# Feed-forward, product and mixture stages joined into one program per engine

**Profile.** How to read it: one execution, slowest core, us unless ns; L and a number is a source line. 1 busy time by engine, 2 the same in 40 slices (tenths; PEclk the granted TensorE clock), 3 DMA queues, 4 the chain that set the end, 5 groups by cost and what they waited for, 6 DMA issues and landing times. The chain is left out here.

```text
span 1377.0 us, 24227 instructions
## 1 busy us (share of the span) xinstructions
PE 1143.9 (83%) x5826; PEld 736.8 (54%) x5836; DVE 1065.5 (77%) x4667; ACT 787.6 (57%) x1519; POOL 883.7 (64%) x967
## 2 busy tenths in 40 slices
PE   5767775179999970999999999999958886399998
PEld 4323333145555530777777777777724443155555
DVE  5667566257777756899999999999857786599996
ACT  2765552023444321899999999999813332234443
POOL 3157776677777102999999999999822223756540
PEclk9676655579999995899999999999979999599999
DMA  8999992301000000000000000000000001212110
GB/s 327 377 394 359 373 369 72 70 2 14 11 11 9 12 21 4 1 1 0 0 0 0 0 0 0 0 0 0 1 32 15 15 15 39 57 41 57 40 47 16
DMA packets 37331, 96.46 MB, mean 70 GB/s; under 512 B 20706, under 2 KB 26895, under 8 KB 32786
## 3 DMA queue, kind: packets, MB, share of 16 engines
q1 hardware_dynamic: 14862, 80.45, 14.9%
q0 software_dynamic: 12288, 13.10, 4.7%
q10 hardware_dynamic: 10116, 2.16, 0.9%
HBM read 89.14 MB, written 6.54 MB: 69 GB/s over the span
## 5 line engine op out<-in xcount | busy, mean ns | idle before, releaser
L1780 PE MATMUL ffn_bank_z<-ffn_wc,ffn_turned 128*128 128x128 f32 x1920 | 279.4, 289 | 0.0
L1780 PEld LDWEIGHTS ffn_bank_z<-ffn_wc,ffn_turned 128*128 128x128 f32 x1920 | 233.6, 192 | 54.8 <-issue 54.8
L1746 POOL TENSOR_TENSOR ffn_rstd<-ffn_moments,minus_half 128x4 f32<-128x4 f32 x240 | 241.5, 1006 | 24.1 <-DVE ffn_moments L1728 19.2
L1719 DVE BATCH_NORM_STATS2 ffn_stats<-ffn_silu 128x6 f32<-128x128 f32 x960 | 199.3, 270 | 1.1 <-ACT ffn_silu L1685 1.1
L1753 POOL TENSOR_TENSOR ffn_scaled<-ffn_silu,ffn_rstd 128x384 f32<-128x384 f32 x240 | 198.6, 828 | 0.0
L1707 DVE SCALAR_TENSOR_TENSOR ffn_blend<-ffn_tanh,ffn_bank_z 128x512 f32<-128x512 f32 x232 | 159.5, 687 | 24.1 <-ACT ffn_tanh L1679 7.1
L1769 PE MATMUL ffn_bank_t<-ident,ffn_scaled 128*128 128x128 f32 x960 | 145.5, 275 | 25.7 <-POOL ffn_scaled L1753 25.7
L1685 ACT ACTIVATE ffn_silu<-ffn_blend 128x512 f32<-128x512 f32 x240 | 151.2, 630 | 0.0
L317 ACT ACTIVATE signs<-adj_rows 128x4096 bf16<-128x4096 f32 x32 | 115.3, 3616 | 62.2 <-DMA adj_rows<-in_adj 62.2
L767 POOL DMA_INDIRECT g<-t_rows,idx x96 | 92.7, 965 | 86.8 <-DVE idx L422 49.1
L1690 ACT ACTIVATE ffn_turned<-ffn_bank_t 128x512 f32<-128x512 f32 x240 | 143.2, 597 | 8.6 <-PE ffn_bank_t L1769 7.8
(11 more groups left out here) (334 smaller groups left out, 1911.7 us busy)
## 6 DMA issues: line engine op xcount, KB each, us to landing
adj_rows<-in_adj SPq DMA_DIRECT2D x32, 2048.0 KB, 14.3
x<-in_x SPq DMA_DIRECT2D x2, 1024.0 KB, 6.8
own_h<-t_rows SPq DMA_DIRECT2D x16, 128.0 KB, 2.2
y_rows<-y SPq DMA_DIRECT2D x4, 512.0 KB, 2.6
out<-x SPq DMA_DIRECT2D x8, 256.0 KB, 2.0
g<-t_rows,idx POOLq DMA_INDIRECT x96, 7.5
val<-in_adj,value_idx POOLq DMA_INDIRECT x96, 4.7
eg<-e_rows,idx POOLq DMA_INDIRECT x96, 2.5
```

Of the source, the lines that this page charges most:

```text
L1719: ins = nc.vector.bn_stats(stats[j % 2][:, q, 0:6], act_out[j % QUADS][:, q, :])
L1746: nc.gpsimd.tensor_tensor(rstd[j % 4][:, :], moments[j % 4][:, :, 1], k.minus_half[:, 0:QUAD], ALU.pow).then_inc(s_rstd, 1)
L1780: mm = nc.tensor.matmul(out, turned_sb[j % 2][:, q * C:(q + 1) * C], k.ffn_wc[:, :], start=False, stop=(q == QUAD - 1))
```

**Starting point.**

| | us |
|---|---|
| median of 3 runs | 1377.45 (1377.37 to 1379.84) |
| the profiled execution | 1378.69 |
| its span | 1377.0 |
| last DVE instruction of the dense attention ends | 510.92 |
| first feed-forward item (ACT tanh) | 544.56 |
| last TensorE result of the feed-forward added, ends | 1000.33 |
| GpSimd's power of all 32 tiles, starts and takes | 1008.04, 5.43 |
| first transposes of the product stage | 1016.13 |
| last rows of y sent to DRAM | 1163.48 |
| first gather of y's rows | 1167.26 |
| split of the expert bias on DVE, starts | 1173.61 |

**Reference program.**

```python
def step(h, _):                                   # L0_ffn, 30 times
    h = h + 0.01 * jnp.tanh(h)
    h = h * jax.nn.sigmoid(h)
    h = _layernorm(h, ln_w, ln_b)
    h = jnp.einsum('bsc,dc->bsd', h, W) + b
...
node = h @ W1                                     # L1_gnn, K = 16
hw = jnp.einsum('nc,kcf->nkf', h, W2)
x = jnp.einsum('nk,nkf->nf', node, hw)
x = adj @ x
x = jax.nn.relu(x + node @ b)
...
for e in range(E):                                # L1_ffn, top 2 of 8
    h = jax.nn.gelu(tokens @ w1[e] + b1[e], approximate=False)
    out = out + combine[:, e:e + 1] * (h @ w2[e] + b2[e])
...
x = x + _L0_gnn_ref(...); x = x + _L0_ffn_ref(...)
x = x + _L1_gnn_ref(...); x = x + _L1_ffn_ref(...)
```

**Change tried.** The five blocks become two: the weights of the feed-forward and of the products with the first layer norm, and one block in which every engine runs the feed-forward, the products and the mixture one behind the other, held only by semaphores. All eight PSUM banks are shared by the stages. The feed-forward's weights are loaded in the attention stage, the products' weights in the weights block, the experts' weights at the start of the long block. The adds at the feed-forward's end are taken together with the next layer norm's statistics, in pairs of quads. The product loop is unrolled, the transposes of the next quad stand inside the present one, the zeroing of the gather buffer is gone, and y is stored by quads. The first mixture quad is summed tile by tile, with a semaphore for each tile's gathers. Without the changed indentation, in its core:

```diff
         def _(sp):
-            for to, of in ((wt, "ffn_wt"), (ln_w, "ln_w"), (ln_b, "ln_b"), (b_row, "ffn_b")):
-                sp.dma_start(to[:, :], d[of]).then_inc(w_in, 16)
+            sp.dma_start(k.poly_w1[:, 0:KPOLY], d["w1"]).then_inc(poly_in, 16)
+            sp.dma_start(w1t[:, :], d["w1t"]).then_inc(poly_in, 16)
+            sp.dma_start(bk[:, :], d["bk"]).then_inc(poly_in, 16)
+            sp.dma_start(k.poly_w2[:, :, :], d["w2"]).then_inc(k.poly_loaded, 16)
...
             normalise(k, dve_, k.x, k.f0, rsd)
+            dve_.wait_ge(poly_made, 1)
+            nc.vector.tensor_copy(k.poly_w1[:, KPOLY:], bank_p[:, 0:C])
...
+    def add(dve_, g):
+        dve_.wait_ge(s_z, ITEMS - QUADS + g + 1)
+        xg = k.x[:, g * QUAD:(g + 1) * QUAD, :]
+        nc.vector.tensor_tensor(xg, xg, bank_z[g % 4][:, :].rearrange("p (q c) -> p q c", q=QUAD),
+                                ALU.add).then_inc(s_blend, 1)
+        dve_.wait_ge(s_blend, ITEMS + g + 1)
...
+    def gpsimd(pool):
+        for i in range(QUADS // 2):
+            pool.wait_ge(ready, i + 1)
+            ts = slice(i * PAIR, (i + 1) * PAIR)
+            nc.gpsimd.tensor_tensor(k.rstd[:, ts], k.var[:, ts], k.minus_half[:, ts], ALU.pow).then_inc(rsd, 1)
+        for t in range(TILES):
...
-                    nc.vector.tensor_copy(slots[:, bass.ts(t, SLOTS_SHARE)], zeros[:, :])
...
+        for g in range(QUADS):
+            add(dve_, g)
+            tile_stats(k, k.x, slice(g * QUAD, (g + 1) * QUAD))
+            if g % 2 == 1:
+                layer_moments(k, dve_, link, ready, slice((g - 1) * QUAD, (g + 1) * QUAD))
+            if g == 4 or g == 6:
+                norm(g // 2 - 2)
+        for t in range(TILES):
+            b, q = t % 2, t // QUAD
+            if t % QUAD == 0 and 1 <= q < QUADS - 1:
+                norm(q + 1)
+            dve_.wait_ge(seeded, t + 1)
...
+                if t == 0:
+                    added(pe, QUADS - 4 + n)
+                elif n == 0:
+                    pe.wait_ge(seeded, t)
                 else:
-                    pe.wait_ge(summed, t * STEPS + 4 * n)
+                    pe.wait_ge(summed, STEPS * (t - 1) + 4 * n)
                 nc.tensor.matmul(bank_w[n][:, :], lhs, k.poly_w2[:, 4 * n:4 * n + 4, :], start=True,
                                  stop=True).then_inc(wide, 1)
+            if j == 2 and q + 1 < QUADS:
+                turn(q + 1)
...
+        y_made.stored_all(pool)
+        for j in range(QUAD):
+            for s in (2, 0, 1):
+                gather(nc, k.yg[:, 0, j, s, :], k.y_all, k.idx[:, j, s:s + 1]).then_inc(first_in[j], 16)
+        for g in range(1, QUADS):
...
+        def first_tiles(link):
...
+            for j in range(QUAD):
+                zj, xj = k.z[:, j, :], k.x[:, j, :]
+                dve_.wait_ge(first_in[j], 16 * CHUNKS)
+                for s in range(2):
+                    dve_.wait_ge(rounds, QUAD if s == 0 else QUAD + 2 * j + 1)
+                    add(j, k.yg[:, 0, j, s, :], k.val[:, j, s:s + 1])
+                dve_.wait_ge(rounds, QUAD + 2 * j + 2)
+                dve_.wait_ge(edged, j + 1)
+                link(nc.vector.tensor_tensor(zj, zj, bank_2[j][:, 0:C], ALU.add))
+                link(nc.vector.scalar_tensor_tensor(xj, zj, 0.0, xj, ALU.max, ALU.add))
+                ins = nc.vector.bn_stats(stats[:, j, :], xj)
+            link(ins)
...
+        @block.vector
+        def _(dve_):
+            rows.vector(dve_)
+            products.vector(dve_)
+            mixes.vector(dve_)
```

More of the change, by code:

```diff
@@ L10 @@
+from collections import namedtuple
 from contextlib import ExitStack, contextmanager
@@ L58 @@
 ITERS = 30
+Stage = namedtuple("Stage", "sync scalar vector gpsimd tensor")
 class Core:
@@ L148, in layer_stats, with tile_stats, layer_moments @@
 def layer_stats(k, eng, link, x, ready, ts=slice(0, TILES)):
+    tile_stats(k, x, ts)
+    layer_moments(k, eng, link, ready, ts)
+def tile_stats(k, x, ts):
+    for t in range(ts.start, ts.stop):
+        ins = k.nc.vector.bn_stats(k.stats[:, t, :], x[:, t, :])
+    ins.then_inc(k.stats_s, 1)
+    k.stats_n += 1
+def layer_moments(k, eng, link, ready, ts):
     nc = k.nc
@@ L152, in layer_stats @@
     mean, var = k.mean[:, ts], k.var[:, ts]
[L153 to L156, removed]
     eng.wait_ge(k.stats_s, k.stats_n)
@@ L1093, in _ @@
             t1 = k.t1_dram.rearrange("(p t) c -> p t c", t=TILES)
+            wt, ln_w, ln_b, b_row = k.ffn_in
+            for to, of in ((wt, "ffn_wt"), (ln_w, "ln_w"), (ln_b, "ln_b"), (b_row, "ffn_b")):
+                sp.dma_start(to[:, :], d[of]).then_inc(k.ffn_loaded, 16)
             for m in range(PAIRS):
@@ L1571, in _ @@
             nc.tensor.matmul(bank_b[:, 0:C], k.ones[0:1, 0:3], b_row[:, :], start=False, stop=True).then_inc(averaged, 1)
+            pe.wait_ge(poly_in, 16 * 3)
+            nc.tensor.matmul(bank_p[:, 0:C], w1t[:, :], bk[:, :], start=True, stop=True).then_inc(poly_made, 1)
         @block.gpsimd
@@ L1601, in normalise, with feed_forward @@
                                   ALU.subtract, ALU.mult)
-def feed_forward(k):
+def feed_forward(k, st, banks):
     nc = k.nc
[L1613 to L1731, removed]
-            for g in range(QUADS):
-                dve_.wait_ge(s_z, ITEMS - QUADS + g + 1)
-                xg = k.x[:, g * QUAD:(g + 1) * QUAD, :]
-                nc.vector.tensor_tensor(xg, xg, bank_z[g % 4][:, :].rearrange("p (q c) -> p q c", q=QUAD),
-                                        ALU.add).then_inc(s_blend, 1)
-        @block.gpsimd
-        def _(pool):
-            def do_rstd(j, base):
-                wait(pool, s_var, j, base, 1)
-                wait(pool, s_scaled, j, base, -3)
-                wait(pool, s_own_scaled, j, base, -3)
-                nc.gpsimd.tensor_tensor(rstd[j % 4][:, :], moments[j % 4][:, :, 1], k.minus_half[:, 0:QUAD],
-                                        ALU.pow).then_inc(s_rstd, 1)
-            def do_scale(j, base):
-                wait(pool, s_rstd, j, base, 1)
-                wait(pool, s_turn, j, base, 1 - QUADS)
-                n = QUAD - 1
-                nc.gpsimd.tensor_tensor(scaled[j % QUADS][:, 0:n, :], act_out[j % QUADS][:, 0:n, :],
-                                        rstd[j % 4][:, 0:n].rearrange("p (q o) -> p q o", o=1).broadcast_to([P, n, C]),
-                                        ALU.mult).then_inc(s_scaled, 1)
-            schedule(pool, [(do_rstd, T_RSTD), (do_scale, T_SCALE)])
-        @block.tensor
-        def _(pe):
-            bias = k.ffn_bias[:, :].rearrange("p (o c) -> p o c", o=1).broadcast_to([3, QUAD, C])
-            def do_turn(j, base):
-                wait(pe, s_scaled, j, base, 1)
-                wait(pe, s_own_scaled, j, base, 1)
-                wait(pe, s_copy, j, base, -3)
-                for q in range(QUAD):
-                    mm = nc.tensor.transpose(bank_t[j % 4][:, q * C:(q + 1) * C], scaled[j % QUADS][:, q, :],
-                                             k.ident[:, :])
-                mm.then_inc(s_turn, 1)
-            def do_product(j, base):
-                wait(pe, s_copy, j, base, 1)
-                wait(pe, s_blend, j, base, QUADS - 3)
-                nc.tensor.matmul(bank_z[j % 4][:, :], k.ones_bf[0:3, :], bias, start=True, stop=False)
-                for q in range(QUAD):
-                    out = bank_z[j % 4][:, q * C:(q + 1) * C]
-                    mm = nc.tensor.matmul(out, turned_sb[j % 2][:, q * C:(q + 1) * C], k.ffn_wc[:, :],
-                                          start=False, stop=(q == QUAD - 1))
-                mm.then_inc(s_z, 1)
-            schedule(pe, [(do_turn, T_TURN), (do_product, T_PRODUCT)])
@@ L1787, in poly_weights @@
-def poly_weights(k, d):
-    nc = k.nc
-    st = ExitStack()
-    with st:
-        w1t, bk = k.sb("poly_w1t", [KPOLY, C], stack=st), k.sb("poly_bk", [KPOLY, C], stack=st)
-        bank = k.ps("poly_w_bank", [P, 512], st)
-        w_in, made, ready, rsd = (
-            k.sem("poly_w_in"), k.sem("poly_w_made"), k.sem("ln2_var"), k.sem("ln2_rstd"))
+    act_out = [k.sb(f"ffn_silu{i}", [P, QUAD, C], stack=st) for i in range(QUADS)]
+    scaled = [k.sb(f"ffn_scaled{i}", [P, QUAD, C], stack=st) for i in range(QUADS)]
@@ new lines, in feed_forward @@
+    tanh = [k.sb(f"ffn_tanh{i}", [P, QUAD, C], stack=st) for i in range(2)]
+    blend = [k.sb(f"ffn_blend{i}", [P, QUAD, C], stack=st) for i in range(2)]
+    turned_sb = [k.sb(f"ffn_turned{i}", [P, BANK], stack=st) for i in range(2)]
+    stats = [k.sb(f"ffn_stats{i}", [P, QUAD, 9], stack=st) for i in range(2)]
+    moments = [k.sb(f"ffn_moments{i}", [P, QUAD, 2], stack=st) for i in range(4)]
+    rstd = [k.sb(f"ffn_rstd{i}", [P, QUAD], stack=st) for i in range(4)]
+    s_own_scaled = k.sem("ffn_s_own_scaled")
@@ new lines, in feed_forward, with schedule, step @@
+    bank_t, bank_z = banks[0:4], banks[4:8]
+    s_tanh, s_blend, s_silu, s_var, s_rstd, s_scaled, s_turn, s_copy, s_z, dve = (
```

(261 more changed lines are left out.)

769 lines of the change are left out of this document (327 added, 442 removed).

**Estimate beforehand.** The prediction took a chain of hand-overs as the bound: feed-forward's start and end, product stage, first mixture quad. Savings of 3.4 + 30 + 2 = 35.4 us gave 1342 us, range 1333 to 1352.

**Effect.** Faster: a run takes 2.8% less time than it did.

The changed kernel took 1338.72 us in the median of four runs against 1377.41 us for the kernel before in the same session: a ratio of 0.9718, 95% interval 0.9677 to 0.9759. One of the four runs took 2777.26 us, twice the rest, and is left out of the ratio; the other three lie between 1336.02 and 1340.44, with 1336.99 in their middle. The profiled execution has a span of 1335.3 us.

A forecast was written before the change was run, and what follows sets the result against it.

The forecast's parts named there:

- Step 1: Start of the feed-forward: weights loaded earlier let DVE start right after the barrier, about 3.4 us less.
- Step 2: Feed-forward's end: layer-norm work fills DVE's waits, 18.6 us to the first sum, plus 1.5 us for TensorE's unrisen clock.
- Step 3: Product stage's middle: TensorE is full at full clock, so dropping DVE's zero copies gives nothing; tile pitch stays 3.68 us.
- Step 4: Product stage: unrolling removes the break at each pair of quads; sums take 121.5 us, 139.8 before.
- Step 5: Last sums to first mixture power: GpSimd's 18 gathers bound; smaller store and no barrier give 1 us, tile-by-tile quad 1.
- Step 6: Rest of the kernel, outside the changed hand-overs: unchanged.
- The way to a slower time: Product stage: late instructions make a tile 5 us instead of 3.68, costing 42 us, 1384 us; slower by over 0.2%: 0.03.

**Why the prediction was right, and where its terms were off.**

The main cause of the shorter time is the order of work at two hand-overs, not the barriers, the loop or the dropped copies. The kernel took 1338.7 us against 1377.4. With the two orders of before put back in the changed program, at the feed-forward's end and between pairs of quads, it took 1367.5 us, 29.6 above the changed program with only DVE's zero copies put back (1337.8, the changed kernel's own time within 1 us). That does not show that the barriers and the loop could have stayed: a barrier between the two stages would keep TensorE's first tile from running beside the last adds, as it now does, and no run has the new order inside a loop.

**Step 1, weights loaded earlier, 3.4 us.** Right: DVE had waited 3.86 us for the loads and now waits 0.06; the copy moved into this block cost 0.20, so 3.6 us were won.

**Step 2, the layer norm done inside DVE's waits at the feed-forward's end.** The mechanism was right, the forecast time too long. The forecast was 18.6 us of DVE work from the first add to the first sum and 1.5 us for a slow TensorE, 20.1 in all; it measured 17.47, against 31.45 before. The DVE chain itself took 17.5 us (982.82 to 1000.36): the four short chains of moments cost about 0.75 us each in place of 1.0, and the two normalised quads 1.0 in place of 1.1. The 1.5 us were not paid: TensorE did run slowly at first (granted clock 0.53 from 995.6 to 1000.4, 0.85 us for a product that takes 0.43 later), but on the first tile, while DVE was still at its adds. With the layer norm put back in one piece and still no barrier, the stretch took 29.95 us.

**Step 3, TensorE sets the pitch in the product stage, so dropping DVE's copies of zeros into the gather buffer gives nothing.** Right: with the 32 copies put back the stage took 123.9 us in place of 123.4.

**Step 4, the breaks between pairs go, the stage takes 121.5 us.** The breaks went, but the stage took 123.35 us in place of 139.81. The term that was mis-sized is the price of a quad's hand-over inside the stage: 0.6 us of transposes were forecast. The transposes move the next tile back by 0.44 only, but the tile during which DVE normalises the next quad is longer by 0.52, as TensorE's rows of the changed kernel show:

```profile
1016.71 4.12 PE L1945 MATMUL bank<-poly_w,poly_ht 128*128 128x512 f32 x8
1020.67 0.41 PE L1935 MATMUL bank<-poly_w,poly_ht 128*128 128x144 f32 x2
1020.92 3.60 PE L1945 MATMUL bank<-poly_w,poly_ht 128*128 128x512 f32 x8
1024.35 0.60 PE L1923 MATMUL bank<-ident,poly_h 128*128 128x128 f32 x4
```

The eight products of that tile take 4.12 us in place of 3.60: each bank must be read by DVE's sums of the tile before, and those stand behind 1.79 us of normalisation. The next such tile shows both, DVE's normalisation and TensorE's weight load (PEld) held up until the sums are done; in a tile without a normalisation these loads wait 0.24 us:

```profile
1030.44 1.79 DVE L1892 TENSOR_SCALAR poly_h<-x,mean,rstd 128x128 f32<-128x128 f32 x4
...
1033.32 0.30 PEld L1945 LDWEIGHTS bank<-poly_w,poly_ht 128*128 128x128 f32 x2 [0.74 <-DVE poly_sums L1915]
```

Seven transposes at 0.44 and six normalisations at 0.52 make 6.2 us in place of the 4.2 forecast, about the 1.9 us that the stage took longer than forecast. The prediction credited the unrolling with ending the breaks; that attribution fell. Unrolled, but with both quads of a pair normalised and transposed at the pair's start, the stage took 138.8 us, within 1.0 of the loop.

**Step 5, GpSimd's 18 gathers bound the first mixture quad before and after, 2 us.** The size was near, 2.85 us, but the path was right only for after. Before, GpSimd stood idle for 0.99 us behind its 18th gather until DVE's variance came; now the variance waits 2.6 us for GpSimd. So the quad taken tile by tile gave what it took to make the gathers the bound: from the first gather to the first power the time fell from 25.52 to 24.30 us. From the last sum to the first gather it fell from 5.25 to 3.62. Of these 1.63 us, 0.76 are two small GpSimd instructions with their gaps that stood ahead of the first gather (1166.50 to 1167.26) and are now done at 986.06, which the prediction did not count. The rest stands where the last store became smaller and the barrier fell; no run separates them.

**Step 6, the rest unchanged.** Right: the thirty rounds took 446.20 us against 446.19, the mixture behind its first power 183.7 against 184.2.

**The way to a slower time, instructions arriving too late in the unrolled stage,** did not come about: the pitch of two tiles without a hand-over stayed at 3.68 us, with TensorE full.

In sum 35.4 us were forecast and 37.4 are found in the stages of the change. The gain at the feed-forward's end was put 2.6 us too small (11.4 forecast, 14.0 measured) and that of the product stage, the largest, 1.9 us too large (18.3 forecast, 16.5 measured). That these nearly cancelled is luck, and the sum is closer than its terms. The other 4.3 us of the difference between the two profiled spans lie ahead of the changed stages, in a stretch that differs by 6 us between executions of the same code.

**What to carry to other kernels.**

Where stages follow one another on the same engines, look in the timeline for relays, stretches where one engine works and the others wait in turn, and count what they cost from the last use of the bounding engine to its next. Move the next unit's preparation behind the present unit's work on each engine; dropping the barriers, the loop and the copies in the old order gave 1.7 us in these stretches here, the order 28 to 30. A preparation put inside a full stage is not free: ask not only how long it takes on the full engine, but which buffers the helper engine then frees later.

**What the runs showed of the hardware.**

GpSimd's power has a price that goes with its columns: 5.44 us for 128x32, 1.65 for 128x8, 1.05 for 128x4. Cut in four it costs more in sum, 6.73 us (1.65, 1.72, 1.72 and 1.64), but each part can start as soon as its own eight tiles are ready, and three of the four ran here while DVE was still at its adds.

TensorE was slow after its idle stretch in each relay looked at here. With both quads of a pair prepared at the pair's start, the granted clock was 0.98 while TensorE stood idle before the transposes (1031.0 to 1033.4), 0.50 during them (1033.4 to 1035.6), which is 1.2 of 2.4 GHz, and 1.00 again from 1037.5; over these 8 us it was 0.79 on average, and 1.00 where there was no relay. In the changed kernel it was 0.50 from 524 to 536 us, with no matmul in that window, and 1.00 in the full windows of the product stage. The Trainium skill, "TensorE: Matmul & The Clock Gate", Part 1, has the clock at 1.2 GHz by default and at 2.4 while the engine has been busy. The traces agree.

A gather's issue on GpSimd took 0.94 or 0.95 us for the four that ran in the kernel before while DVE stood idle (from 1168.63), but 1.80, 1.52 and 1.52 us for the first three of the changed kernel, which ran while DVE split the expert bias into three bf16 parts; before the change, three beside the same split took 1.56, 1.64 and 1.51 us. One more at the split's start took 0.94, so not every instruction of it slows a gather. The Trainium skill, "GPSIMD Engine Reference", section 1, says that GpSimd shares its SBUF interfaces with VectorE, with contention under some of VectorE's instructions. These rows agree with it, though no run here took the split away to show the cause.
